# Order of the convolutions at the start of an image in a selective-scan and attention kernel

## The edit

The scans' convolution is made first. The gate's four groups of matmuls stand one by one ahead of the first projection, ahead of the first step-size matmuls, and two behind them. The strided convolutions are cut into 32 pieces that TensorE does at units 1 to 6 (three a unit, the last with one) and 8 to 11 (four a unit), into two buffers instead of four; level 2's projection goes from unit 1 to unit 13, and the rows made from it move with it (units 14 to 17, then one unit later than before). The gate's sigmoid by exponential, addition, reciprocal and product (ScalarE and VectorE) becomes one Silu on ScalarE at unit 45, with two table loads. The strided convolutions' weights and some columns of the arrays lie elsewhere in memory, so that nothing overlaps.

```diff
@@ -152,6 +154,11 @@
...
 CENTRE_BANK, VAR_BANK, RING_BANK = 2, 3, 4
+CONV_STEPS = [(_k, _o, _ci, _q) for _k in range(2) for _o in range(DT) for _ci in range(DT) for _q in range(4)]
+CONV_AFTER = {_u: CONV_STEPS[3 * _u - 3:min(3 * _u, 16)] for _u in range(1, 7)}
+CONV_AFTER |= {_u: CONV_STEPS[4 * _u - 16:4 * _u - 12] for _u in range(8, 12)}
...
@@ -234,21 +241,20 @@
...
         XP = region(18432, [CT, L1])
-        C2 = region(22528, [DT, 4, D])
-        C3 = region(24576, [DT, 4, D])
+        C2 = region(30720, [DT, 4, D])
+        C3 = region(16768, [DT, 4, D])
         FALL = region(12032, [FCOLS])
...
         Y3 = region(19328, [DT, L3])
-        ZE = region(19456, [DT, L1])
...
         SPP = region(3072, [L1])
-        DELTA = region(4096, [DCOLS])
-        DU = region(4096 + DCOLS, [DCOLS])
+        DU = region(4096, [DCOLS])
+        DELTA = region(4096 + DCOLS, [DCOLS])
         LSQS = region(11520, [DT, QUARTER])
...
@@ -606,21 +612,30 @@
...
-                    for n, (w, j, o) in enumerate([(w, j, o) for w in (wz, wf) for j in range(2) for o in range(DT)]):
+                    def conv_in(w, n):
+                        j, o = divmod(n % 4, DT)
                         for ct in range(CT):
...
-                    def conv_2x2(k, o):
-                        w, src, side, bank = ((C2, F1, 32, 4), (C3, F2, 16, 6))[k]
+                    for n in range(4):
+                        conv_in(wf, n)
+                    def conv_2x2(k, o, ci, q):
+                        w, src, side, bank = ((C2, F1, 32, 2), (C3, F2, 16, 3))[k]
                         n = side * side // 4
-                        for ci in range(DT):
-                            v = src[:, ci, :].rearrange("p (h a w c) -> p h a w c", h=side // 2, a=2, c=2)
-                            for q in range(4):
-                                mm = pe.matmul(ps[:, bank + o, 0:n], w[:, ci, q, P * o:P * o + P], v[:, :, q // 2, :, q % 2],
-                                               start=ci == 0 and q == 0, stop=ci == DT - 1 and q == 3)
-                        mm.then_inc(conv_pe.sem, 1)
+                        if o == 0 and ci == 0 and q == 0:
+                            if k == 0:
+                                pe.wait_ge(*c23_in(32))
+                                pe.wait_ge(*step_act(2))
+                            else:
+                                pe.wait_ge(*conv_act(6))
+                        v = src[:, ci, :].rearrange("p (h a w c) -> p h a w c", h=side // 2, a=2, c=2)
+                        mm = pe.matmul(ps[:, bank, n * o:n * o + n], w[:, ci, q, P * o:P * o + P], v[:, :, q // 2, :, q % 2],
+                                       start=ci == 0 and q == 0, stop=ci == DT - 1 and q == 3)
+                        if ci == DT - 1 and q == 3:
+                            mm.then_inc(conv_pe.sem, 1)
...
@@ -644,7 +659,7 @@
...
                         if t < 4:
-                            pe.wait_ge(*conv_act(12 if t < 2 else 14))
+                            pe.wait_ge(*z_act(t + 1))
                         else:
...
@@ -707,26 +722,22 @@
...
-                    pe.wait_ge(*conv_act(8))
+                    conv_in(wz, 4)
                     for j in range(2):
-                        if j == 1:
-                            pe.wait_ge(*conv_act(10))
+                        pe.wait_ge(*conv_act(2 * j + 2))
                         mm = project(1, j, 0, BANK, F1[:, :, BANK * j:BANK * j + BANK])
                         mm.then_inc(xp_pe.sem, 1)
+                    conv_in(wz, 5)
                     for j in range(2):
...
                     mm.then_inc(dt_pe.sem, 1)
-                    pe.wait_ge(*c23_in(32))
-                    conv_2x2(0, 0)
+                    conv_in(wz, 6)
+                    conv_in(wz, 7)
                     pe.wait_ge(*hi_act(1))
...
                     spread_level_1(1, 1, 0)
-                    conv_2x2(0, 1)
-                    pe.wait_ge(*conv_act(12))
-                    conv_2x2(1, 0)
-                    conv_2x2(1, 1)
                     ahead = 0
...
@@ -734,12 +745,14 @@
...
                             sum_states(u - 2)
-                        if u == 1:
-                            pe.wait_ge(*step_act(2))
+                        for piece in CONV_AFTER.get(u, ()):
+                            conv_2x2(*piece)
+                        if u == 13:
+                            pe.wait_ge(*conv_act(8))
                             for j in range(2):
...
                             mm.then_inc(xp_pe.sem, 1)
-                        elif u == N_STATE + 1:
+                        elif u == N_STATE + 2:
                             pe.wait_ge(*dts_act(4))
...
@@ -961,19 +974,28 @@
...
                     nc.scalar.preload_act_table_set(EXP_AND_LN)
-                    for n, (k, j, o) in enumerate([(k, j, o) for k in range(2) for j in range(2) for o in range(DT)]):
+                    def keep_in(dst, bias, n, done):
+                        j, o = divmod(n % 4, DT)
                         act.wait_ge(*conv_pe(n + 1))
-                        nc.scalar.activation((Z, F1)[k][:, o, BANK * j:BANK * j + BANK], ps[:, n, :], ACT.Identity,
-                                             bias=f1_b[:, o:o + 1] if k else vec("in_bz", o)).then_inc(conv_act.sem, 1)
-                        if n == 3:
-                            act.wait_ge(*conv_act(4))
-                            for h in range(DT):
-                                nc.scalar.activation(ZE[:, h, :], Z[:, h, :], ACT.Exp, scale=-1.0).then_inc(conv_act.sem, 1)
+                        nc.scalar.activation(dst[:, o, BANK * j:BANK * j + BANK], ps[:, n, :], ACT.Identity, bias=bias(o)).then_inc(done.sem, 1)
+                    def keep_z(n):
+                        keep_in(Z, lambda o: vec("in_bz", o), n, z_act)
+                    for n in range(4):
+                        keep_in(F1, lambda o: f1_b[:, o:o + 1], n, conv_act)
+                    def gates():
+                        act.wait_ge(*z_act(4))
+                        nc.scalar.preload_act_table_set(SILU)
+                        for h in range(DT):
+                            nc.scalar.activation(Z[:, h, :], Z[:, h, :], ACT.Silu).then_inc(z_act.sem, 1)
+                        nc.scalar.preload_act_table_set(EXP_AND_LN)
                     def keep_conv(k, o):
-                        dst, n, name, bank = ((F2, L2, "c2_b", 4), (F3, L3, "c3_b", 6))[k]
-                        act.wait_ge(*conv_pe(8 + 2 * k + o + 1))
-                        nc.scalar.activation(dst[:, o, :], ps[:, bank + o, 0:n], ACT.Identity, bias=vec(name, o)).then_inc(conv_act.sem, 1)
+                        dst, n, name, bank = ((F2, L2, "c2_b", 2), (F3, L3, "c3_b", 3))[k]
+                        act.wait_ge(*conv_pe(8 + 2 * k + 2))
+                        nc.scalar.activation(dst[:, o, :], ps[:, bank, n * o:n * o + n], ACT.Identity, bias=vec(name, o)).then_inc(conv_act.sem, 1)
...
@@ -1047,8 +1069,6 @@
...
                             act.wait_ge(*(sp_pool(5 * (i - 1) + 4) if i else sp_dve(4)))
-                        if u == 0:
-                            act.wait_ge(*conv_pe(12))
                         if u >= 2:
...
@@ -1090,56 +1110,60 @@
...
+                    keep_z(4)
                     for j in range(2):
...
                     keep_rows(0)
+                    keep_z(5)
                     steps(0)
...
                     for q in range(3):
-                        first_quad(q, SPQ[:, q, :] if q < 2 else DU[:, 0:L1])
+                        first_quad(q, SPQ[:, q, :] if q < 2 else H[:, 0, :])
                     keep_low(0)
-                    keep_conv(0, 0)
-                    keep_conv(0, 1)
+                    keep_z(6)
+                    keep_z(7)
                     decays(0)
                     steps(1)
-                    keep_conv(1, 0)
-                    keep_conv(1, 1)
                     for u in range(N_UNITS):
...
                             decays(u + 1)
-                        if u == 1:
+                        if u == 2:
+                            exponential(1)
+                        elif u == 3:
+                            quad(1, 0)
+                        elif u == 5:
+                            quad(1, 1)
+                        elif u == 7:
+                            keep_conv(0, 0)
+                            keep_conv(0, 1)
+                            quad(1, 2)
+                        elif u == 12:
+                            keep_conv(1, 0)
+                            keep_conv(1, 1)
+                        elif u == 13:
                             act.wait_ge(*xp_pe(3))
...
                                 keep_dt(ps[:, 2 + j, :], slice(BANK * j, BANK * j + BANK))
-                        elif u == 2:
+                        elif u == 14:
                             keep_rows(1)
-                            exponential(1)
-                        elif u == 3:
-                            quad(1, 0)
```

(72 more changed lines are left out.)

## What the kernel has to compute

```python
xz = _conv1x1(input_f, in_w, in_b)
x, z = jnp.split(xz, 2, axis=1)
f1 = _conv1x1(x, c1_w, c1_b)
f2 = _conv2s2(f1, c2_w, c2_b)
f3 = _conv2s2(f2, c3_w, c3_b)
...
# _ssm, for the levels f1, f2, f3, in both directions
xd = jnp.einsum('bdl,kd->blk', x, xw)
delta = jax.nn.softplus(jnp.einsum('blr,dr->bld', dts, dtw) + dtb)
dA = jnp.exp(delta[..., None] * A)
dBx = delta[..., None] * Bs[:, :, None, :] * xt[..., None]
h = h * da + dbx                    # one step of the scan over 1024, 256 or 64 points
y = (h * c) summed over 16 states + xt * Dv, then a layer norm
...
out = out1 * jax.nn.silu(z)
return _conv1x1(out, out_w, out_b)
```

## The kernel as it stood

| | before |
|---|---|
| time, median of 3 (lowest to highest) | 6444.13 us (6443.85 to 6449.7) |
| time of the profiled execution | 6445.83 us |
| its span | 6444.2 us |
| mean granted TensorE clock | 0.968 of full speed |
| TensorE busy | 5621.0 us (87%) |
| VectorE busy | 4505.9 us (70%) |
| ScalarE busy | 2496.7 us (39%) |
| GpSimd busy | 3072.8 us (48%) |

### Profiler output for the unedited kernel

How to read it: one execution, slowest core, us unless ns; L and a number is a source line. 1 busy time by engine, 2 the same in 40 slices (tenths; PEclk the granted TensorE clock), 3 DMA queues, 4 the chain that set the end, 5 groups by cost and what they waited for, 6 DMA issues and landing times. The chain is left out here.

```text
span 6444.2 us, 51336 instructions
## 1 busy us (share of the span) xinstructions
PE 5621.0 (87%) x17632; PEld 2508.4 (39%) x17632; DVE 4505.9 (70%) x5738; ACT 2496.7 (39%) x3252; POOL 3072.8 (48%) x1460
## 2 busy tenths in 40 slices
PE   6879988799878998789988899878997789977899
PEld 3333443434334343343433444334443344433434
DVE  3985559865597665966569665696647967479574
ACT  2533335333353333533335333453424434244332
POOL 0863418544185442844338353383534825248352
PEclk9999999999999999999999999999999999999999
DMA  3420024100141002410024100240003400034001
GB/s 122 147 79 0 4 79 147 69 1 27 64 150 59 0 27 73 150 50 0 27 86 147 39 1 26 99 150 24 1 26 106 153 14 1 30 113 146 10 1 39
DMA packets 101755, 401.01 MB, mean 62 GB/s; under 512 B 11465, under 2 KB 12513, under 8 KB 96865
## 3 DMA queue, kind: packets, MB, share of 16 engines
q1 hardware_dynamic: 101440, 397.20, 17.7%
HBM read 379.16 MB, written 17.99 MB: 62 GB/s over the span
## 5 line engine op out<-in xcount | busy, mean ns | idle before, releaser
L1594 POOL TENSOR_TENSOR arena<-arena 128x1024 f32<-128x1024 f32 x512 | 1204.2, 2358 | 1605.9 <-DVE arena L1323 1468.0
L1622 POOL TENSOR_TENSOR arena<-arena 128x1024 f32<-128x1024 f32 x448 | 1078.9, 2408 | 1483.7 <-ACT arena L1238 1431.0
L1323 DVE TENSOR_TENSOR_SCAN arena<-arena,ps 128x512 f32<-128x512 f32 x1024 | 1279.5, 1250 | 0.2
L677 PE MATMUL ps<-arena,ident 128*128 128x512 f32 x2048 | 1004.4, 611 | 81.7 <-POOL arena L1594 81.7
L1057 ACT ACTIVATE arena<-arena,vecs 128x1024 f32<-128x1024 f32 x512 | 587.2, 1147 | 700.1 <-DVE arena L1323 662.4
L1466 DVE TENSOR_REDUCE maxima<-ps 128x1 f32<-128x1024 f32 x512 | 607.7, 1221 | 245.0 <-PE ps L841 240.4
L1238 ACT ACTIVATE arena<-ps 128x1024 f32<-128x1024 f32 x512 | 519.4, 1024 | 667.2 <-PE ps L864 649.3
L1303 DVE TENSOR_TENSOR ps<-arena,ps 128x512 f32<-128x512 f32 x1024 | 699.6, 684 | 34.3 <-PE ps L652 33.6
L652 PE MATMUL ps<-scans,sel 96*128 96x512 bf16 x1024 | 371.6, 393 | 331.5 <-DVE arena L1323 301.3
L862 PE MATMUL ps<-qk_parts 128*128 128x512 f32 x2048 | 623.1, 426 | 24.8 <-DVE arena L1479 14.8
L677 PEld LDWEIGHTS ps<-arena,ident 128*128 128x128 f32 x2048 | 387.0, 194 | 414.5 <-issue 269.8
(11 more groups left out here) (161 smaller groups left out, 7471.9 us busy)
## 6 DMA issues: line engine op xcount, KB each, us to landing
arena<-c_rows SPq DMA_DIRECT2D x552, 512.0 KB, 3.7
arena<-in_x SPq DMA_DIRECT2D x34, 1024.0 KB, 8.7
arena<-in_c SPq DMA_DIRECT2D x16, 1024.0 KB, 6.4
arena<-in_fc SPq DMA_DIRECT2D x8, 2048.0 KB, 13.4
out<-arena SPq DMA_DIRECT2D x32, 512.0 KB, 2.8
arena<-in_proj SPq DMA_DIRECT2D x9, 1024.0 KB, 4.8
arena<-in_fc SPq DMA_DIRECT2D x1, 4096.0 KB
wqkv<-in_qkv SPq DMA_DIRECT2D x1, 3072.0 KB
```

Source lines behind the costliest of these rows:

```text
L677: mm = pe.matmul(out, ident[:], HC[:, u % 3, BANK * k:BANK * k + BANK], start=False, stop=n == N_STATE - 1)
L1323: ins = nc.vector.tensor_tensor_scan(h[:, cs][:, w], DECAY[:, u % 2, cs][:, w], ring(t)[:, w], start, ALU.mult, ALU.add)
L1594: ins = nc.gpsimd.tensor_tensor(HC[:, u % 3, :], H[:, u % 3, :], CB[:, j % 3, :], ALU.mult)
L1622: nc.gpsimd.tensor_tensor(sums, PR[:, 0, :] if kt == 1 else sums, PR[:, i % 4, :], ALU.add).then_inc(den_pool.sem, 1)
```

## Forecast, written ahead of the run

Bound by the dependent chain from first matmul to first scan (51.2 us), then VectorE's drives and scans. 7.8 - 3 = 4.8 us, perhaps 6: 5.4 us an image, 43 us for eight, 6401 us, range 6380 to 6426.

## Timing with the edit

Faster: a run takes 1.0% less time than it did.

| | before | after |
|---|---|---|
| time, median of 4 (lowest to highest) | 6444.69 us (6443.85 to 6449.7) | 6378.48 us (6374.48 to 6381.74) |
| ratio to before, 95% interval | | 0.9896 (0.9882 to 0.991) |
| span of the profiled execution | 6444.2 us | 6379.0 us |
| mean granted TensorE clock | 0.968 | 0.969 |

The account below looks back on a forecast made before the run.

Parts of the forecast that it names:

- The removed vector work: Two reciprocals, 13.0 us on VectorE, ran before its first needed input, so removing them was to buy nothing.
- The Silu's own place: Silu with its table loads was to fit the gaps of ScalarE.
- The earlier start: Ahead of each image's first scan: projection ends 10.4 us earlier, 2.5 us exposed at step-size matmuls, scan about 7.8 us earlier.
- 16.9 + 13.9 - 16.9 - 3.4: Before the first projection: gate and scans' convolutions before, less the scans' one with slow opening and one gate piece: 10.4 us.
- 3 us an image given back: First units of scans: about 6.5 us of new waits against at most 3.7 us before, of which one remains.
- in case gaps overlap: Net gain of 4.8 us an image, perhaps 6 if the gaps overlap; 5.4 us was taken.
- both large terms: Exposed waits among the first units: about 2 us at the D terms' unit, 2.4 us for the moved projection.
- the strongest way to a slower kernel: First units' pieces run at the lower clock, row matmuls queue: 11 us an image, near 6470 us; chance of slower 0.03.

## Afterwards

### Why the time fell by more than was forecast

The forecast was 6401 us (6380 to 6426); the time is 6378.48 us, 1.5 us below that range. The direction was right and the gain was 66 us instead of 43.

**The main cause.** The kernel is faster because each image's first scan starts 8.5 us earlier, 43.2 us after the start of the image instead of 51.7 us (68 us in eight images). It does so because TensorE, which stands on the chain of work to the first scan, no longer does the gate's convolution ahead of the scans' one (four groups of matmuls, 16.8 us). Two of the four now run while ScalarE and VectorE make the first softplus and TensorE has nothing to do that the first scan needs; the other two still stand in the chain. Of the 16.8 us, 8.0 us are won, as the slow opening of an image's matmuls now falls on the scans' convolution and two of the gate's groups stay. With the gate's four groups put back in front, and all else as changed, the kernel took 6440.13 us, as before (ratio 0.9996, 0.9986 to 1.0005). The place beside the softplus was not free: before, strided convolutions stood there. With all strided convolutions put back ahead of the first row matmul, gate order as changed, VectorE waited 9.08 us for that row and the kernel took 6469.48 us. So neither move pays without the other. The cheap place that pays for both is the first scans, where TensorE had time left: in a steady unit of the kernel before it stood idle for 1.15 us ahead of one row in each unit of 3.48 us.

The rest of the sum is small: 68 us from the starts, less 2 us that the first two groups of scans lost (0.25 us an image), is the 66 us measured. It is a sum over one profiled execution of each kernel, and closes no better than the stages scatter (the time ahead of the first image was 90.95 us before and 93.34 us after).

**The removed vector work brings nothing.** The forecast gave the sigmoid's work on VectorE (reciprocals 13.0 us an image, additions 1.4 us, products 2.3 us) no part in the gain, as VectorE ran them while it waited for the scans' convolution. That held: the kernel before with the Silu alone took 6441.28 us (ratio 0.9998, 0.9988 to 1.0008). The Silu's own place is free too. ScalarE after the change, timeline:

```profile
1090.04 1.28 ACT L990 ACT_TABLE_LOAD   x1
1091.33 2.01 ACT L992 ACTIVATE arena<-arena 128x1024 f32<-128x1024 f32 x2
1093.35 1.28 ACT L993 ACT_TABLE_LOAD   x1
1094.65 2.39 ACT L1077 ACTIVATE arena<-arena,vecs 128x1024 f32<-128x1024 f32 x2
```

Two loads and two Silus are 4.6 us (1090.04 to 1094.65); the next decays follow at 1094.65, VectorE has no idle row there, and that group of units takes 59.0 us before and after. The Trainium skill, "ScalarE: Activation LUTs", section "What ACT_TABLE_LOAD costs", gives 1283 ns for the load and 1380 ns more for a drain. The trace agrees on the load (1.28 us) and shows no drain: each load starts within 0.02 us of the end of the work before it, the Silu 0.01 us after the first load's end, the decay 0.02 us after the second's. So the measured 1.28 us is the price here.

**The earlier start: right, and the surplus is luck.** The forecast had 10.4 us from the groups that leave the front, less 2.5 us for the one that delays the step-size matmuls, and wrote 7.8 us; its own terms (16.9 + 13.9 - 16.9 - 3.4, then less 2.5) give 8.0 us. From the end of an image's first 32 matmuls to its first scan it is 34.27 us before and 26.26 us after, 8.0 us in each of the eight images. The other 0.5 us of the 8.5 us lies in the first 32 matmuls, which begin at the lower clock (15.5 to 17.1 us in single images of the two kernels), and in the wait for them; that much came by luck, as the kernel before with the Silu alone, in which TensorE's order is that of before, starts its first scan 1.0 us earlier in the same way. In the second image they took 15.69 us instead of 16.92 us. The start of single images lies between 50.3 and 52.5 us before and between 42.1 and 44.5 us after.

**The step that failed: 3 us an image given back.** The forecast charged the first 16 units of scans with about 6.5 us of late rows: 0.4 us in each of four units for the strided pieces, 2 us in the unit with the D terms, 2.4 us for the moved projection (as they stand, these are 6.0 us). Against at most 3.7 us of such waits before, it took 3 us net off the gain. Measured, these units became 1.8 us shorter, and the next 16 units 2.05 us longer, together 0.25 us. These 2.75 us, with the 0.7 us between 7.8 and 8.5 us and less the 0.6 us that the forecast had added back in case gaps overlap, are the whole miss of 2.9 us an image. In the kernel before, two drives of the second image waited 1.35 and 1.33 us:

```profile
937.63 1.14 PE L652 MATMUL ps<-scans,sel 96*128 96x512 bf16 x3 [3.29 <-ACT arena L976]
938.05 0.70 DVE L1303 TENSOR_TENSOR ps<-arena,ps 128x512 f32<-128x512 f32 x1 [1.35 <-PE ps L652]
...
940.39 5.80 PE L627 MATMUL ps<-arena,xw 128*104 128x512 f32 x8
...
946.45 0.70 DVE L1303 TENSOR_TENSOR ps<-arena,ps 128x512 f32<-128x512 f32 x1 [1.33 <-PE ps L652]
```

The first row matmul had to wait until ScalarE had copied the strided convolutions out of the row buffers (L976), and the other stood behind level 2's projection. After the change both waits are gone: the unit with the D terms costs 0.26 us (0.25 to 0.60 in the eight images) and the moved projection 0.70 us (0.70 to 0.72).

The fault was in how two rows of the timeline were paired. A row matmul at 958.99 was set against the drive at 960.39, so that about 1 us seemed to be free. But TensorE makes the rows ahead of their use: a row is released by a scan and used by the third drive issued after that scan's start, not by the next. These rows of the kernel before show it:

```profile
957.49 1.21 DVE L1323 TENSOR_TENSOR_SCAN arena<-arena,ps 128x512 f32<-128x512 f32 x1
...
960.97 1.21 DVE L1323 TENSOR_TENSOR_SCAN arena<-arena,ps 128x512 f32<-128x512 f32 x1
...
962.10 0.67 DVE L1303 TENSOR_TENSOR ps<-arena,ps 128x512 f32<-128x512 f32 x1
```

The scan at 957.49 sets the row at 958.99 free, and the program's numbering has that row used two scans later, by the drive that follows the scan at 960.97, at 962.10. The room was 3.1 us, not 1.4. The 1.7 us between them are about what both large terms were off by: 2 us less 1.7 leaves 0.3 us for the D terms (0.26 measured), and 2.4 us less 1.7 leaves 0.7 us for the projection (0.70 measured). Work that comes in unit after unit uses such a lead up only if it does not fit the unit. Three pieces fit: over the 10 us from 936 to 946 TensorE was busy all the time, one unit took 3.46 us of TensorE, and VectorE's unit takes 3.48 us (957.49 to 960.97). With four pieces a unit, a unit took 3.89 us, the first 16 units together took 2.0 us longer and the kernel took 6403.41 us. So the feared cost is real, but begins one piece further on.

**What was given back elsewhere.** The 2.05 us in units 17 to 32 (group 1) were not in the forecast. 0.96 us is a row behind level 2's step-size matmuls, which now share a unit with the D terms; 0.79 us is GpSimd's softplus, finished one unit later. These two, and the share that the buffers and the projection have in the 1.8 us won in the first 16 units, are read from the waits alone; no run put any of them back by itself.

### What to carry to other kernels

Ahead of a dependent chain, order the engine's queue by what the chain needs next. Then ask what stood in the gap that you fill, as the displaced work may cost as much as the move brings: here one move without the other was worth nothing or less. For work put into a steady loop, count the engine's whole work per turn against the turn's length, and find for each produced buffer which consumer takes it, by the semaphore counts, before calling the time to the next consumer slack. An engine's removed work is worth what it ended last, and here 16.7 us an image of it ended nothing.

### What the runs showed of the hardware

TensorE's clock made unit 2 cheap or dear. After the change the three pieces of unit 1 ran at 0.50 of full speed (1.2 GHz, 2.66 us for six matmuls that took 1.47 us later), and the D terms behind them, in unit 2, ran at 0.99 (2.4 GHz). The forecast had named this as the strongest way to a slower kernel; the pieces did run at the lower clock, but no drive waited behind them in unit 1. Stretches of after (length, then busy time and count of PE, PEld, DVE, ACT, POOL; granted clock, DMA share, GB/s):

```profile
924.00:930.00 6.00, 3.48 (x9) 2.27 (x9) 5.97 (x8) 1.15 (x1) 2.36 (x1) 0.50 0.01 3
930.00:936.00 6.00, 5.79 (x20) 2.92 (x18) 5.87 (x7) 3.90 (x4) 4.06 (x2) 0.99 0.46 174
936.00:946.00 10.00, 10.00 (x36) 6.06 (x35) 9.87 (x12) 6.66 (x7) 7.41 (x4) 1.00 0.40 141
```

With the strided convolutions in front, unit 1 had only rows, and the D terms themselves ran at 0.50:

```profile
938.50:944.50 6.00, 1.61 (x3) 0.30 (x3) 6.00 (x7) 1.15 (x1) 2.35 (x1) 0.67 0.00 0
944.50:950.50 6.00, 5.51 (x7) 2.32 (x8) 5.62 (x7) 4.16 (x4) 4.32 (x2) 0.50 0.45 175
```

Two D-term matmuls took 1.91 us instead of 1.02, and the drive waited 1.79 us instead of 0.26 us, with less work on TensorE (1.34 to 1.80 us against 0.25 to 0.60 us in the eight images). As these two traces read, the pieces in unit 1, which nothing waited for, did the slow part in place of the D terms. By the Trainium skill, "TensorE: Matmul & The Clock Gate", section "What's actually happening", the default state is the throttled one and activity releases it; the two traces agree (0.50 to 0.99 behind the pieces, 0.50 kept behind rows alone).
